# GpSimd in place of VectorE for the low parts of split weights and tokens in layer 1

### What is the reference?

```python
def _moe_forward(x, gate_w, w_gate, w_up, w_down):
    b, s, d = x.shape
    T = b * s
    h = x.reshape(T, d)
    logits = h @ gate_w.T
    scores = jax.nn.softmax(logits.astype(jnp.float32), axis=-1)
    topk_w, topk_idx = jax.lax.top_k(scores, K)
    cw = jnp.zeros((T, E), jnp.float32)
    cw = cw.at[jnp.arange(T)[:, None], topk_idx].add(topk_w)
    y = jnp.zeros((T, d), x.dtype)
    for e in range(E):
        g = h @ w_gate[e].T
        u = h @ w_up[e].T
        out = jax.nn.silu(g) * u @ w_down[e].T
        y = y + cw[:, e:e + 1].astype(x.dtype) * out
```

### What was edited?

The seven subtractions are issued to GpSimd, all behind `pool_starts` and in the order of `PARTED`, in place of VectorE. Their operands, their sizes and the semaphores that they wait for and raise stay as they were; the token part waits for `x_ready` too.

```diff
--- before.py
+++ after.py
@@ -2191,21 +2191,22 @@
         act.wait_ge(self.x_ready, TT)
         self.nc.scalar.activation(self.x_parts[0][:], self.x_t[:, :, OWN], ACT.Copy).then_inc(self.his, 1)
 
-    def dve_part_x(self, dve):
-        dve.wait_ge(self.his, 1)
-        self.nc.vector.tensor_tensor(self.x_parts[1][:], self.x_t[:, :, OWN], self.x_parts[0][:].bitcast(F32), ALU.subtract).then_inc(self.los, 1)
+    def pool_part_x(self, pool):
+        pool.wait_ge(self.x_ready, TT)
+        pool.wait_ge(self.his, 1)
+        self.nc.gpsimd.tensor_tensor(self.x_parts[1][:], self.x_t[:, :, OWN], self.x_parts[0][:].bitcast(F32), ALU.subtract).then_inc(self.los, 1)
 
     def act_part(self, act, n):
         i, s = self.PARTED[n]
         self.wait_loaded(act, s)
         self.nc.scalar.activation(self.w_hi[n], self.raw(s)[:, i * KH * FP1:(i + 1) * KH * FP1], ACT.Copy).then_inc(self.his, 1)
 
-    def dve_part(self, dve, n):
+    def pool_part(self, pool, n):
 
         i, s = self.PARTED[n]
-        self.wait_loaded(dve, s)
-        dve.wait_ge(self.his, n + 2)
-        self.nc.vector.tensor_tensor(self.w_lo[:, self.columns_lo(i, s)], self.raw(s)[:, i * KH * FP1:(i + 1) * KH * FP1],
+        self.wait_loaded(pool, s)
+        pool.wait_ge(self.his, n + 2)
+        self.nc.gpsimd.tensor_tensor(self.w_lo[:, self.columns_lo(i, s)], self.raw(s)[:, i * KH * FP1:(i + 1) * KH * FP1],
                                      self.w_hi[n].bitcast(F32), ALU.subtract).then_inc(self.los, 1)
 
     def pe_half(self, pe, i, s, out):
@@ -2406,6 +2407,9 @@
         pool.wait_ge(xn_made2, 1)
         mixer.pool_setup(pool)
         mixer.pool_starts(pool)
+        experts.pool_part_x(pool)
+        for n in range(len(experts.PARTED)):
+            experts.pool_part(pool, n)
 
     def tensor_program(pe):
 
@@ -2578,8 +2582,6 @@
         mixer.dve_convolve(dve, *mixer.turns[3])
         experts.dve_gate(dve, 1)
         turns.dve_b(dve)
-        experts.dve_part_x(dve)
-        experts.dve_part(dve, 0)
         scan.dve_start(dve)
         for s in range(1, STEPS):
             if s == 1:
@@ -2598,9 +2600,6 @@
             if s == TURN:
                 scan.dve_out(dve)
                 end.dve_gate(dve, scan.y_out, mixer.gate_took)
-            if s == INSIDE:
-                for n in range(1, len(experts.PARTED)):
-                    experts.dve_part(dve, n)
             if PRODUCTS < s and s + 1 < experts.NS:
                 experts.dve_gate(dve, s + 1)
             if s == TURN + 1:
```

### What does the profiler show before the change?

The page is one execution under the profiler, slowest core; times in us unless marked ns, Lnnn a source line. Parts: engine busy times, 40 slices in busy tenths (PEclk is TensorE's granted clock), DMA queues, the critical chain, the costliest instruction groups (busy, mean ns, idle before and its releaser), DMA issues.

```text
span 237.6 us, 5528 instructions; the slowest of 8 cores (236.3 to 237.6 us)
## 1 busy us (share of the span) xinstructions
PE 227.3 (96%) x2086; PEld 161.5 (68%) x2086; DVE 141.5 (60%) x483; ACT 129.7 (55%) x334; POOL 3.4 (1%) x14
## 2 busy tenths in 40 slices
PE   8899989999999999989999989999989999999994
PEld 7677657787765787657665645666787766569683
DVE  2336786766676358897246228241664899994471
ACT  2438777587667679554331334112649787764240
POOL 1000000000000000000000003000000000000000
PEclk9999999999999999999999999999999999999999
DMA  5999999999430150894199989999799780000000
GB/s 140 264 288 286 303 327 347 317 349 327 178 132 4 38 182 3 162 302 160 43 286 308 343 261 300 340 344 310 268 299 303 257 177 3 0 0 3 4 3 29
DMA packets 13799, 47.45 MB, mean 200 GB/s; under 512 B 1336, under 2 KB 6856, under 8 KB 12744
## 3 DMA queue, kind: packets, MB, share of 16 engines
q1 hardware_dynamic: 13480, 46.45, 63.0%
q10 hardware_dynamic: 288, 0.59, 0.8%
HBM read 46.86 MB, written 0.17 MB: 198 GB/s over the span
## 4 chain that ended last, share of the span: by engine, by line
PE 82%; DVE 9%; ACT 3%; issue 3%; DMA 2%; DVEq 0%; ACTq 0%
PE banks L1274 15%; PE banks L1299 7%; PE banks L612 5%; PE banks L621 5%; PE banks L2249 4%; PE banks L665 3%; PE banks L2214 3%; PE banks L633 3%; PE banks L87 3%; PE banks L643 2%; PE banks L1286 2%; PE banks L2060 2%; DMA k_x_res<-in_x 2%; PE banks L2069 2%; PE banks L848 2%
## 5 line engine op out<-in xcount | busy, mean ns | idle before, releaser
L1274 PE MATMUL banks<-k_raw,l_kv 128*32 128x256 f32 (+1 forms) x640 | 36.8, 381 | 0.0
L679 ACT ACTIVATE k_raw<-k_raw,at_nb 128x256 f32<-128x256 f32 (+1 forms) x64 | 28.2, 444 | 14.2 <-DVE at_nb L702 14.2
L1274 PEld LDWEIGHTS banks<-k_raw,l_kv 128*32 128x32 f32 x640 | 19.6, 110 | 14.5 <-issue 2.5
L1384 DVE TENSOR_TENSOR x_x_g<-l_kv,banks 128x256 f32<-128x256 f32 x20 | 8.3, 419 | 29.3 <-ACT l_kv L1359 29.3
L1359 ACT ACTIVATE l_kv<-banks 128x256 f32<-128x256 f32 x20 | 7.7, 384 | 26.5 <-PE banks L1274 26.4
L702 DVE CUSTOM_DVE_ANT_0 k_raw<-banks,k_small 128x256 f32<-128x256 f32 (+1 forms) x64 | 18.9, 352 | 4.3 <-PE banks L635 4.3
L1299 PE MATMUL banks<-k_raw,x_x_g_t 128*32 128x256 f32 (+1 forms) x320 | 19.1, 379 | 0.0
L718 DVE COPY at_pt_b<-banks 128x256 f32<-128x256 f32 x16 | 6.8, 424 | 17.0 <-PE banks L653 17.0
L712 DVE TENSOR_SCALAR k_raw<-k_raw,at_ri 128x256 f32<-128x256 f32 (+1 forms) x64 | 16.1, 316 | 0.6
L612 PE MATMUL banks<-at_hn_t,k_raw 128*128 128x256 f32 x64 | 15.3, 382 | 0.6 <-DVE at_pt_b L718 0.6
L1299 PEld LDWEIGHTS banks<-k_raw,x_x_g_t 128*32 128x32 f32 x320 | 10.3, 110 | 6.7
(11 more groups left out here) (381 smaller groups left out, 453.4 us busy)
## 6 DMA issues: line engine op xcount, KB each, us to landing
k_raw<-in_x_w SPq DMA_DIRECT2D x32, 768.0 KB, 15.5
k_raw<-in_x_w SPq DMA_DIRECT2D x6, 1088.0 KB, 12.5
k_raw<-in_wq_tiles SPq DMA_DIRECT2D x4, 512.0 KB, 12.6
k_raw<-in_x_w SPq DMA_DIRECT2D x2, 960.0 KB, 13.9
k_raw<-in_wo_tiles SPq DMA_DIRECT2D x3, 512.0 KB, 12.5
k_raw<-in_in_w SPq DMA_DIRECT2D x1, 1344.0 KB, 12.2
k_raw<-in_in_w SPq DMA_DIRECT2D x1, 1160.0 KB, 12.6
k_raw<-in_delta SPq DMA_DIRECT2D x1, 1024.0 KB, 16.1
```

The source lines that it names most:

```text
L679: op = self.nc.scalar.activation(p, p, ACT.Exp, scale=-1.0, bias=self.nb[:, u % 2, n:n + 1], accum_out=self.rs[:, u % 2, n:n + 1])
L1274: mm = self.nc.tensor.matmul(self.ps_uv[u % 2][rows, i * 2 * FS0:(i + 1) * 2 * FS0], self.buf["x"][:, c, first:first + Q1], self.moving(tu ...
```

### What were the times without the change?

| | before |
|---|---|
| median of 3 runs | 239.43 us (238.99 to 239.7) |
| profiled execution, its own time | 239.1 us |
| its span (slowest core) | 237.6 us |
| PE busy | 227.3 us (96%) |
| PEld busy | 161.5 us (68%) |
| DVE busy | 141.5 us (60%) |
| ACT busy | 129.7 us (55%) |
| POOL busy | 3.4 us (1%), 14 instructions |
| chain that ended last | PE 82%, DVE 9%, ACT 3%, issue 3%, DMA 2% |

### Faster or slower?

The edit hardly moved the run time (+0.33%).

| | before | after |
|---|---|---|
| median | 239.47 us (20 runs) | 240.33 us (20 runs) |
| ratio | | 1.0033, 95% interval 1.0019 to 1.0046 |
| profiled execution, its own time | 239.1 us | 240.03 us |
| its span (slowest core) | 237.6 us | 238.3 us |

What follows compares the result with a forecast made beforehand. TensorE, busy 28.30 of 28.30 us, was taken to set the time; GpSimd holding up DVE's convolution, 1.9 to 2.1 us less 0.3 us slack, added 1.7 us: 239.4 + 1.7 = 241.1 us, range 239.2 to 242.3 us.

Steps and rivals of the forecast that it cites:

- removing the work from VectorE gives nothing back: From 197.6 to 225.9 us TensorE sets the time, so DVE's removed work (0.87 us for the first weights) saves nothing by itself.
- GpSimd would be done in time: GpSimd, even at half of DVE's rate, finishes all six weight low parts before the products need them.
- A GpSimd instruction reading SBUF holds up such a DVE step for its whole length: At DVE's six two-operand convolution steps from 194.06 us (2.45 us): two GpSimd instructions add 1.9 to 2.1 us, less 0.3 slack.
- the forecast's price: Length of two GpSimd instructions, tokens and first weights: 1.3 us at DVE's rate, 2.6 us at half; taken as 1.9 to 2.1.
- The strongest way to the other side: DVE and GpSimd don't hold each other up; convolution keeps its pace, time stays 239.4 us, perhaps 239.2 us; chance about 0.35.

### Why was the prediction wrong?

The forecast was slower by 1.7 us, to 241.1 us (239.2 to 242.3 us); measured were 240.33 us against 239.47 us, slower by 0.33% (1.0019 to 1.0046). The direction and the range held by luck: the reason given for the loss did not occur, another one did, and the size was twice too large.

**The main cause of the measured time** is the place of VectorE's code. The seven subtractions and their waits were 13 instructions of VectorE's program. Without them the jump at the end of that program, over 171 unused instructions, lands in code that is not yet loaded: VectorE is at the first of the closing barriers 1.76 us behind its last sum (median of eight cores) where it was there 0.21 us behind it, so that it comes last in place of ScalarE (0.78 us), and the time from the last sum to the end grows from 2.54 to 3.50 us, while the last sum itself is not later (234.73 against 234.81 us on the profiled cores). With 13 waits that cost nothing put into VectorE's program, and GpSimd still doing the subtractions, the loss was gone: 239.48 us, ratio 1.0001 (0.9982 to 1.0021). With the kernel before left as it was, and only 100 unused instructions added where VectorE jumps over them, the loss was there without any work on GpSimd: 240.89 us, ratio 1.0068 (1.0043 to 1.0093). By the Trainium skill ("Runtime: NRT & Kernel Launch", instruction fetch mechanics), code is loaded ahead in sequence, and a taken branch whose target lies outside the two blocks at hand forces a load before the engine can go on; the trace of the kernel with the 100 unused instructions agrees, with a code packet 1.0 us behind the jump and VectorE's arrival 2.4 to 2.7 us behind its last sum. The same section gives blocks of 16 KB; here the instruction queue whose packet moved with VectorE's code loads packets of 8 KB (12 packets, 0.10 MB in the profile's part 3), so 8 KB goes.

**That removing the work from VectorE gives nothing back** was right: TensorE is busy for 28.30 of 28.30 us from 197.6 us on in both traces, and the last sum moved by 0.08 us.

**That GpSimd would be done in time** was right: the first product that waits for a low part starts at 207.60 us, and GpSimd had that part at 198.55 us; the last two parts were there at 217.53 us, and their products come behind 222 us. (The forecast took the product at 207.71 us in the kernel before for one that reads a low part. It multiplies high by high and only waits for the low part; the first that reads one starts at 208.14 us, which changes nothing.) GpSimd is the slower engine for this work, though: 704 elements take it 1.67 us against VectorE's 0.88 us, and one such subtraction took 4.48 us, begun while VectorE's scan of 4.42 us ran. The Trainium skill's "GPSIMD Engine Reference" (elementwise) has it 1.96 times slower on a two-input addition; the trace agrees, with 1.67 / 0.88 = 1.9.

**"A GpSimd instruction reading SBUF holds up such a DVE step for its whole length"** is the step that failed. It was to lengthen the six convolution steps on the path by 1.9 to 2.1 us. They took 2.44 us, as before. The two engines do exclude each other, but in this kernel it was VectorE that had begun: its steps start at 193.87 us, GpSimd's first instruction at 194.06 us, 0.19 us too late (0.19 to 0.20 us on all eight cores). It was GpSimd's instruction that took 2.85 us, where it took 0.79 us in the run in which GpSimd had begun first. When an extra subtraction let GpSimd begin 0.75 us ahead of the steps, they took 4.75 us, TensorE waited 2.0 us and the kernel took 242.75 us. Of the 2.3 us that the steps lost, 1.9 us stand behind the two GpSimd instructions that the forecast had priced at 1.9 to 2.1 us. These two take 0.79 and 1.85 us, 2.64 us in all, so the steps lost less than their whole length, and the forecast's price met the measured one with shorter instructions than there were. The condition of it was not met: it hangs on who comes first. The order could have been read in the kernel before: the high part of the tokens was there at 194.08 us, 0.02 us behind the start of the steps at 194.06 us. The Trainium skill ("SBUF — State Buffer", who interferes with whom) calls the shared pair of ports an exclusive lock, held for the full instruction by the one that starts first; the runs agree on who is held, GpSimd with 2.85 us and VectorE with 4.75 us, and the held steps ended 0.28 to 0.29 us behind the end of GpSimd's instructions. The forecast took the lock from one side only.

**That the rest of the program is unchanged** was never questioned. The sum held only work and waits inside the layer. The strongest way to the other side, 239.4 us because the engines don't hold each other up, would have been right on the layer's time (239.48 us with the 13 waits put in) and wrong for the kernel by the 0.9 us at its end.

**What stays open:** what starts the late load. With three instructions of met waits added to VectorE's program, in place of the 13 that cured it, the load came 0.26 us sooner and the time from the last sum to the end was 3.09 us, between the 2.54 and 3.50 us of the two kernels (240.62 us, ratio 1.0028, 1.0004 to 1.0052, which by itself can't be told from the loss without them); without the hint ahead of the jump (an instruction that announces it) the load came about 0.5 us later and VectorE arrived 0.3 us later, in one profiled execution. The rule that puts the load at 10.2 us ahead of the last sum with one length of the program and at 0.3 us with another isn't shown. Nor is it shown why GpSimd got no turn between VectorE's six steps when the first step came first: five of them start behind GpSimd's instruction (194.06 us) and still went ahead of it, while in the run with GpSimd first its second instruction went ahead of VectorE's second step.

### What carries over to other kernels?

When a change takes instructions out of one engine's program and the time moves by less than a microsecond, compare the time of the last computation with the end of the span before looking for a cause in the work: here the first was 0.08 us earlier and the second 0.7 us later. A jump near the end of an engine's program is on the path if that engine is last at the closing barrier, and its price depends on how many instructions lie ahead of it and under it, used or not; the test is a pad of waits that are already met. Work moved to GpSimd was free here because VectorE's two-operand SBUF instructions on the path came first, by 0.19 us; with GpSimd at work 0.75 us ahead of them they took 2.3 us longer.

### What did the runs show of the hardware?

- A jump whose target wasn't loaded cost VectorE 2.2 us from the jump to the next instruction (234.33 to 236.50 us) with the load starting at 0.13 us behind the jump; with the code at hand it was 0.6 us (234.41 to 235.03 us). ScalarE's program ends with such a jump as well, and in every kernel here it took 2.6 to 3.1 us from it to the next instruction (233.0 to 235.6 us before).
- 100 instructions that are never executed made the kernel 0.68% slower (0.43 to 0.93%).
- GpSimd and VectorE hold each other up in both directions, and one instruction's start decided the cost of those behind it: GpSimd's 256 elements took 2.85 us when VectorE's six steps had begun first and 0.79 us when GpSimd had. VectorE's product of 512 elements (L2100) took 1.07 us in place of 0.67 us while GpSimd finished at 198.55 us. VectorE's instructions with one operand from PSUM kept their time beside GpSimd: 2.29 us for the weighing of 2048 elements (L2112) in both traces.
